# Expert tiles of a mixture of experts: adding DMAs two at a time within an expert, product tiles turned by DMA, down products two tiles later

### What is the reference?

```
x = x + tanh(g_xattn) * xattn(layernorm(x), ctx)            # mLSTM cells, 8 heads
xn = layernorm(x)
w  = softmax over the top 2 of xn @ gate_w (8 experts)
swiglu(x, w1, w2, w3) = (silu(x @ w1) * (x @ w2)) @ w3      # 256 -> 512 -> 256
out = x + tanh(g_ffn) * (sum over experts e of w[e] * swiglu_e(xn) + swiglu_shared(xn))
```

### Which lines change?

It acts on the expert stage and a little on the routing before it.

- TensorE no longer turns `hid`. ScalarE and VectorE write the two f16 halves straight from `hid` in SBUF into `hid_s` (128 x 1024 f16, two buffers, laid over the staging space of the weights), and SyncE turns both halves by one transposing DMA into `hid_x` (two buffers), on the queue that also loads `slot_xt`.
- The down product of tile k comes after the up products of tile k+2 (before, k+1), and takes PSUM banks 4 and 5 in turn; ScalarE's scaling moves with it.
- `added` becomes two semaphores, for even and odd tiles. GpSimd reads from a table `adds_before` how many adds of the other parity must have landed before add k: up to k-1 if tile k is the first of its expert or lies behind the last one, else up to k-3. ScalarE waits for add k-2 before it writes `y` of tile k.
- The weights and token numbers of a slot tile (`slot_meta`) are loaded by ScalarE's DMA queue, two tiles ahead, in place of SyncE's.
- VectorE works out the table with six more small operations; `hot` and `past` become bf16.

```diff
+        turning = stage[:].rearrange("p k n -> p (k n)").bitcast(F16).rearrange("p (k n) -> p k n", k=4)
+        hid_s = [turning[:, k] for k in range(2)]
+        hid_x = [turning[:, 2 + k].rearrange("p (c s) -> p c s", s=P) for k in range(2)]
...
             def load_rows(k, u, i):
                 wait_from(sp, up2, TT + k - 3)
+                sp.sem_inc(turn_order, 1)
                 sp.dma_start_transpose(slot_xt[:, u], slots_h[at(P * k, P), 0:2 * D]).then_inc(slot_xt_in[u], 16)
-                wait_from(sp, added, 16 * (k - 3))
-                sp.dma_start(slot_meta[:, u], slots[at(P * k, P), D:ROW // 2]).then_inc(slot_meta_in[u], 16)
+
+            def turn_hid(k, u):
+                sp.wait_ge(hid_lo, TT + k + 1)
+                sp.sem_inc(turn_order, 1)
+                if not isinstance(k, int) or k > 1:
+                    sp.wait_ge(down_done, TT + k - 1)
+                sp.sem_inc(turn_order, 1)
+                sp.dma_start_transpose(hid_x[u % 2], hid_s[u % 2]).then_inc(hid_turned[u % 2], 16)
 
             for k in range(4):
                 load_rows(k, k, 0)
             for n in (TT - 2, TT - 1):
                 store_shared(n, n % 2)
-            looped(sp, 4, 4, NT - 3, load_rows)
-            for k in range(NT - 3, NT):
-                load_rows(k, k % 4, k // 4)
-            sp.wait_ge(added, 16 * NT)
+
+            def turn_and_load(k, u, i):
+                turn_hid(k, u)
+                load_rows(k + 4, u, i + 1)
+
+            for k in range(4):
+                turn_and_load(k, k, 0)
+            looped(sp, 4, 4, NT - 7, turn_and_load)
+            for k in range(NT - 7, NT - 4):
+                turn_and_load(k, k % 4, k // 4)
+            for k in range(NT - 4, NT):
+                turn_hid(k, k)
+            for p in range(2):
+                sp.wait_ge(added[p], 16 * ((NT + 1 - p) // 2))
...
+            order.then(nc.gpsimd.iota(pairs_i[:], pattern=[[16, (NT + 1) // 2], [0, 2]], base=-16, channel_multiplier=0))
+            order.then(nc.gpsimd.tensor_copy(pairs_f[:], pairs_i[:]))
...
             def add_rows(k, u, i):
                 pool.wait_ge(ye_ready, k + 1)
-                wait_from(pool, added, 16 * k)
-
+                if not isinstance(k, int) or k > 2:
+                    earlier_adds = pool.value_load(adds_before[0:1, at(k)], min_val=16, max_val=16 * NT)
+                    pool.wait_ge(added[1 - u % 2], earlier_adds)
+                elif k > 0:
+                    pool.wait_ge(added[1 - u % 2], 16)
                 pool.sem_inc(add_turn, 1)
                 nc.gpsimd.indirect_dma_start(
                     out=out, out_offset=bass.IndirectOffsetOnAxis(
                         ap=slot_meta[:, u, E:E + 1], axis=0),
-                    in_=y[:, u % 2], in_offset=None, compute_op=ALU.add).then_inc(added, 16)
+                    in_=y[:, u % 2], in_offset=None, compute_op=ALU.add).then_inc(added[u % 2], 16)
...
+            def load_meta(k, u):
+                act.dma_start(slot_meta[:, u], slots[at(P * k, P), D:ROW // 2]).then_inc(slot_meta_in[u], 16)
+
+            def expert_y(k, u, i, ahead=True):
                 e = act.value_load(tile_e[0:1, at(k)], min_val=0, max_val=E - 1)
                 act.wait_ge(down_done, TT + k + 1)
                 act.wait_ge(slot_meta_in[u], 16 * i + 16)
                 if isinstance(k, int) and k < 2:
                     act.wait_ge(y_out[k], 16 * (TT // 2))
-                wait_from(act, added, 16 * (k - 1))
-                nc.scalar.activation(y[:, u % 2], ps[:, 5, 0:D], ACT.Copy,
+                if not isinstance(k, int) or k > 1:
+                    act.wait_ge(added[u % 2], 32 * i + 16 * (u // 2))
+                nc.scalar.activation(y[:, u % 2], ps[:, 4 + u % 2, 0:D], ACT.Copy,
                                      scale=slot_meta[:, u, 0:E].bitcast(F32)[:, at(e)]).then_inc(ye_ready, 1)
+                if ahead:
+                    load_meta(k + 2, (u + 2) % 4)
...
+            def split_high(k, u, i):
+                act.wait_ge(hid_ready, TT + k + 1)
+                if not isinstance(k, int) or k > 1:
+                    act.wait_ge(hid_turned[u % 2], 32 * i + 16 * (u // 2))
+                nc.scalar.activation(hid_s[u % 2][:, 0:HID], hid[:], ACT.Copy).then_inc(hid_hi, 1)
+
             def expert_step(k, u, i):
                 gate_silu(TT + k, u % 2)
-                if not isinstance(k, int) or k > 0:
-                    expert_y(k - 1, (u - 1) % 4, i if u else i - 1)
-                hid_high(TT + k, u % 2)
-
+                split_high(k, u, i)
+                if not isinstance(k, int) or k > 1:
+                    expert_y(k - 2, (u - 2) % 4, i if u > 1 else i - 1, True)
+
+            act.wait_ge(piece_lo, PIECES)
+            act.wait_ge(scattered, 16 * (TOP * TT + PADS))
+            for k in range(2):
+                load_meta(k, k)
             for k in range(4):
                 expert_step(k, k, 0)
             looped(act, 4, 4, NT - 3, expert_step)
             for k in range(NT - 3, NT):
                 expert_step(k, k % 4, k // 4)
-            expert_y(NT - 1, (NT - 1) % 4, (NT - 1) // 4)
+            for k in range(NT - 2, NT):
+                expert_y(k, k % 4, k // 4, False)
...
+                order.then(nc.vector.tensor_tensor(past[:], past[:], per_e[:, 0].unsqueeze(1).broadcast_to([P, NT, E]),
+                                                   ALU.mult))
+                order.then(nc.vector.tensor_reduce(first_f[:, 0], past[:], AX.X, ALU.add))
+                nc.vector.tensor_tensor(first_f[:, 1], first_f[:, 0], count_f[:], ALU.is_equal)
+                order.then(nc.vector.tensor_scalar(first_f[:, 2], count_f[:], per_e[:, 1, E - 1:E], None, ALU.is_ge))
+                order.then(nc.vector.tensor_tensor(first_f[:, 0], first_f[:, 1], first_f[:, 2], ALU.max))
+                nc.vector.scalar_tensor_tensor(adds_before[:], first_f[:, 0], 16.0, pairs_f[:, 1:NT + 1], ALU.mult,
+                                               ALU.add).then_inc(routed, 1)
...
-            def hid_product(n, p):
+            def hid_product(n, p, turned_by_pe=True):
                 dve.wait_ge(silu, n + 1)
                 dve.wait_ge(up2, n + 1)
-                wait_from(dve, hid_tr, n)
+                if turned_by_pe:
+                    wait_from(dve, hid_tr, n)
+                else:
+                    dve.wait_ge(hid_lo, n)
                 nc.vector.tensor_tensor(hid[:], act_g[:], ps[:, 2 + p], ALU.mult).then_inc(hid_ready, 1)
...
+            def split_low(k, u):
+                dve.wait_ge(hid_hi, TT + k + 1)
+                nc.vector.tensor_tensor(hid_s[u % 2][:, HID:2 * HID], hid[:], hid_s[u % 2][:, 0:HID],
+                                        ALU.subtract).then_inc(hid_lo, 1)
+
             def expert_step(k, u, i):
-                hid_product(TT + k, u % 2)
+                hid_product(TT + k, u % 2, isinstance(k, int) and k == 0)
+                split_low(k, u)
                 if isinstance(k, int) and k == 0:
                     shared_y(TT - 1, 1, (TT - 1) // 2)
-                hid_low(TT + k, u % 2)
...
-            def down(n, p, piece):
-                pe.wait_ge(hid_lo, n + 1)
+            def down(n, piece, h_t, bank=5):
                 terms = [(c, a, g) for c in range(KH) for a, g in SPLIT]
                 for k, (c, a, g) in enumerate(terms):
                     w = w16[:, at(piece + 2), g, D * c:D * (c + 1)].rearrange("p o n -> p (o n)")
-                    last = nc.tensor.matmul(ps[:, 5, 0:D], hid_t[:, a, P * c:P * (c + 1)], w,
+                    last = nc.tensor.matmul(ps[:, bank, 0:D], h_t[:, HID * a + P * c:HID * a + P * (c + 1)], w,
                                             start=k == 0, stop=k == len(terms) - 1)
                 last.then_inc(down_done, 1)
+
+            def down_shared(n):
+                pe.wait_ge(hid_lo, n + 1)
+                down(n, 0, hid_t[:].rearrange("p a n -> p (a n)"))
+
+            def down_expert(k, u, i, piece):
+                pe.wait_ge(hid_turned[u % 2], 32 * i + 16 * (u // 2) + 16)
+                wait_from(pe, ye_ready, k - 1)
+                down(TT + k, piece, hid_x[u % 2].rearrange("p c s -> p (c s)"), 4 + u % 2)
...
-                first, last = (isinstance(k, int) and k == n for n in (0, NT - 1))
-                own, before = pieces_of(u), None if first else pieces_of((u - 1) % 4)
-                up_expert(k, u, i, own)
-                if not last:
+                up_expert(k, u, i, pieces_of(u))
+                if not isinstance(k, int) or k < NT - 1:
                     load_expert(k + 1, (u + 1) % 4)
-                if first:
+                if isinstance(k, int) and k == 0:
                     pe.wait_ge(y_ready, TT - 1)
-                    down(TT - 1, 1, 0)
-                else:
-                    if isinstance(k, int) and k == 1:
+                    down_shared(TT - 1)
+                elif not isinstance(k, int) or k > 1:
```

(33 more changed lines are left out.)

### What did one profiled run look like?

How to read it: one execution, slowest core, us unless ns; L and a number is a source line. 1 busy time by engine, 2 the same in 40 slices (tenths; PEclk the granted TensorE clock), 3 DMA queues, 4 the chain that set the end, 5 groups by cost and what they waited for, 6 DMA issues and landing times. The chain is left out here.

```text
span 762.0 us, 18743 instructions
## 1 busy us (share of the span) xinstructions
PE 668.3 (88%) x5394; PEld 482.6 (63%) x5395; DVE 394.6 (52%) x920; ACT 319.5 (42%) x556; POOL 290.3 (38%) x291
## 2 busy tenths in 40 slices
PE   0682999999943999999999999999999999999992
PEld 0671999999942756666666666665666565556551
DVE  5885578777866869766654333332332222233220
ACT  0572444544416965555543333333333333333330
POOL 9100044444364001787775133333333333333332
PEclk9986999999975589999999999999999999999996
DMA  7896232223401013767743333443443433333342
GB/s 224 280 316 188 79 95 86 85 85 98 128 1 56 1 40 140 243 231 240 251 158 124 65 58 57 61 59 56 60 61 54 60 57 57 57 57 57 57 58 28
DMA packets 130668, 79.40 MB, mean 104 GB/s; under 512 B 55521, under 2 KB 123361, under 8 KB 130641
## 3 DMA queue, kind: packets, MB, share of 16 engines
q1 hardware_dynamic: 99184, 50.03, 23.9%
q0 software_dynamic: 14064, 20.45, 14.5%
q10 hardware_dynamic: 17392, 8.58, 4.0%
HBM read 36.30 MB, written 33.42 MB: 91 GB/s over the span
## 5 line engine op out<-in xcount | busy, mean ns | idle before, releaser
L1237 PE MATMUL ps<-w,slot_xt 128*128 x852 | 195.6, 379 | 9.9 <-DMA slot_xt<-slots 9.8
L513 POOL DMA_INDIRECT out_dram<-y,slot_meta x71 | 110.3, 1554 | 232.0 <-ACT y L649 136.1
L1016 DVE TENSOR_TENSOR hid_t<-ps,hid_t 128x512 f16<-128x512 f32 x103 | 71.1, 691 | 172.4 <-ACT hid_t L640 172.3
L1246 PE MATMUL ps<-w,hid_t 128*128 (+1 forms) x1236 | 153.3, 274 | 5.0 <-DVE hid_t L1016 4.2
L1237 PEld LDWEIGHTS ps<-w,slot_xt 128*128 128x128 f16 x852 | 83.3, 98 | 96.6 <-issue 13.3
L1246 PEld LDWEIGHTS ps<-w,hid_t 128*128 128x128 f16 x1236 | 118.5, 98 | 38.6 <-issue 13.4
L649 ACT ACTIVATE y<-ps,slot_meta 128x256 f32<-128x256 f32 x71 | 33.6, 473 | 190.6 <-DMA out_dram<-y,slot_meta 149.3
L1012 DVE TENSOR_TENSOR hid<-act_g,ps 128x512 f32<-128x512 f32 x103 | 70.6, 686 | 77.0 <-PE ps L1237 75.7
L494 POOL DMA_INDIRECT slots<-xr,slot_i x64 | 74.0, 1157 | 79.3 <-DVE slot_i L982 60.1
L1156 PE MATMUL ps<-v_ext,cmat 128*128 (+1 forms) x768 | 94.8, 275 | 0.5 <-DVE hbuf L828 0.5
L1156 PEld LDWEIGHTS ps<-v_ext,cmat 128*128 128x128 f32 x768 | 91.0, 192 | 0.6 <-issue 0.6
(11 more groups left out here) (185 smaller groups left out, 772.6 us busy)
## 6 DMA issues: line engine op xcount, KB each, us to landing
stage<-in_L_ffn_ew_dram SPq DMA_DIRECT2D x24, 512.0 KB, 3.6
qk_split<-split ACTq DMA_DIRECT2D x16, 512.0 KB, 5.0
qs<-qk_split SPq DMA_DIRECT2D x48, 128.0 KB
ks<-qk_split SPq DMA_DIRECT2D x48, 128.0 KB
xs<-in_x_dram SPq DMA_DIRECT2D x16, 256.0 KB, 3.6
c_raw<-in_ctx_dram SPq DMA_DIRECT2D x16, 256.0 KB, 4.9
out_dram<-y SPq DMA_DIRECT2D x32, 128.0 KB, 2.6
stage<-in_L_ffn_sw_dram SPq DMA_DIRECT2D x3, 512.0 KB, 4.6
```

The lines of the kernel that those rows point to most:

```text
L513: nc.gpsimd.indirect_dma_start(out=out, out_offset=bass.IndirectOffsetOnAxis(ap=slot_meta[:, u, E:E + 1], axis=0), in_=y[:, u % 2], in_off ...
L1016: nc.vector.tensor_tensor(hid_t[:, 1], ps[:, 4], hid_t[:, 0], ALU.subtract).then_inc(hid_lo, 1)
L1237: last = nc.tensor.matmul(ps[:, 2 * m + p], x_t[:, D * a + P * c:D * a + P * (c + 1)], w, start=k == 0, stop=k == len(terms) - 1)
L1246: last = nc.tensor.matmul(ps[:, 5, 0:D], hid_t[:, a, P * c:P * (c + 1)], w, start=k == 0, stop=k == len(terms) - 1)
```

### How long did it take before?

| quantity | value |
| --- | --- |
| time, median of 3 (lowest to highest) | 762.45 us (762.29 to 763.09) |
| the profiled execution, its time and its span | 763.76 us, 762.0 us |
| TensorE matmul busy, share of the span | 668.3 us, 88% |
| VectorE, ScalarE, GpSimd busy | 394.6, 319.5, 290.3 us |
| expert stage: start of the first up product | 419.46 us |
| expert stage: first and last adding DMA, start | 429.40 and 755.15 us |
| granted TensorE clock, mean of the span; from 500 to 720 us | 0.939; 1.00 |
| SyncE, issue of one load of `slot_xt` (a transposing DMA) | 1.20 us |
| DMA engines' busy share from 500 to 720 us | 0.38 to 0.42 |

### What happened to the run time?

The edit saved 5.6% of the run time.

The changed kernel took 719.87 us (median of 4, 718.42 to 721.4) against 762.77 us for the kernel before on the same chip (762.29 to 764.19). The ratio is 0.9435, 95% interval 0.941 to 0.946: 43 us, or 5.65%, faster.

A forecast was written before the change was run, and what follows sets the result against it. It took the adding DMAs to bound the kernel before and TensorE, at 3.89 us a tile, after. Stage start 419.5, last up product's end 694, then 10 and 7 give 711; allowances make 716 us, 706 to 748 at 8 in 10.

The forecast's parts named there:

- The pace before: Expert stage before: adding DMAs, 3.8 us to land, y written only after landing, set 4.65 us a tile; TensorE needs 4.33.
- The pace of the adds after: Expert stage: adds overlap within an expert, so an add and its y need about 5 us per two tiles.
- TensorE's time per tile: Expert stage: turning by DMA leaves TensorE 4.33 - 0.44 = 3.89 us a tile.
- The cost of turning by DMA: Expert stage: product tile takes 2.4 us to issue on SyncE, 4 to 5 us to landing; DMA engines some 80% busy.
- The rival of 5 us a tile for both transposing DMAs: Expert stage: transposing DMAs hold the queue, kernel about 785 us; no own chance, slower by over 0.2% got 0.11.
- The sum: Whole kernel: first up product at 419.5, 70 tiles of 3.89 us, last tile, add and end, plus allowances: 716 us.
- the forecast of the tail: Kernel's end: last tile's halves, DMA, down product and y take 10 us, add and end 7 us.
- the 4 us added for late loads and queueing: Whole kernel: allowance of 4 us on top of 711 us, beside 1 to 2 us for the table.

### Why was the prediction right?

**The main cause.** The adding DMAs, each of which waited for the landing of the one before, set 4.65 us a tile, while TensorE needed 4.33 to 4.34. The change shortened that chain to 3.89 us or less and also took 0.44 us a tile off TensorE, so that TensorE alone sets the pace, at 3.89 us. The pace is worth (4.654 - 3.888) x 70 = 53.6 us. Of that, 2.8 us went to a later start of the stage, and 5.8 us to its ends: before, 9.9 us to the first add and 6.9 us behind the last add's start lay outside the 70 steps, 16.8 us, and after it, 22.6 us from the last up product's start to the end. What is left, 45 us, is the difference of the spans, 762.0 and 717.1 us. (The stage is 70 steps and these ends, and not 71 times the pace: 71 x 4.65 would be 330 of its 343 us.) Neither half carries the whole gain by itself. With the adds alone let overlap, TensorE idled no more in the middle of the stage, a tile took 4.34 us, and the kernel was 2.64% faster than before (747.08 against 768.05 us on that chip). With the turning by DMA and the later down products alone, the adds still in single file, they started 4.70 us apart and the kernel was 0.68% slower (773.1 us). Both together are 5.65% faster. Work taken from TensorE was worth nothing until the chain of adds was out of the way, and then it came off each tile in full, 4.34 to 3.89 us.

**The pace before (right, with a detail misread).** The prediction put the chain on the adds, and that holds. It also said that the next tile's y is written only after the landing, as if y were a link of the chain. In the trace before, y written at 642.70 us goes out with the add at 648.01, and another add starts between them, at 643.36. y is written one add ahead; the chain there is landing, next add's issue, landing: 3.8 us to land and 0.8 us to the start of the next. The pace of 4.65 us is measured, so the sum did not suffer. GpSimd in the kernel before:

```profile
643.36 1.55 POOL L513 DMA_INDIRECT out_dram<-y,slot_meta  x1 [3.08 <-ACT y L649]
...
648.01 1.55 POOL L513 DMA_INDIRECT out_dram<-y,slot_meta  x1 [3.10 <-DMA out_dram<-y,slot_meta]
```

**The pace of the adds after (not tested).** The prediction put an add and its y at about 5 us per two tiles, once adds may overlap. The adds never had to go that fast: y comes every 3.89 us, and the adds start as far apart, so only a little of their landing overlaps. It was enough that an add no longer stood 0.8 us behind the landing of the one before. The adds that stay in single file, those of each expert's first tile, were to hide behind the two buffers of y; they do, as TensorE has no idle time from 480 to 680 us.

**TensorE's time per tile (right).** 4.33 - 0.44 = 3.89 us was forecast and 3.89 was measured over 70 tiles. It could be read off the trace before, since single tiles there already ran without a wait.

**The cost of turning by DMA (estimated too high, right in what followed).** SyncE's issue was put at 2.4 us, from the load of `slot_xt` at half the width; it took 1.23 us in most tiles. The landing was put at 4 to 5 us and took 3.5. So the margin was larger than stated, 1.7 us where 0.5 to 1.5 us were left by the estimate: the halves are ready 2.4 us after the up products, the turned tile lands about 6.1 us after them, and the down product starts 7.8 us after them. That margin comes from the second tile of delay: with the down products only one tile later the pace was 5.14 us, and that kernel took 805.31 us in one execution, 4.9% more than the kernel before. The DMA engines were foreseen at some 80% and were at 0.85 of the time. The rival of 5 us a tile for both transposing DMAs did not come about: SyncE issues both in 1.23 + 1.19 = 2.4 us, and a tile takes 3.89 us with both in it. The Trainium skill, page Advanced Engine Details and Errata, section X-Bar Transpose (TRN2), expects 350 to 400 GB/s of a transposing DMA. This case's trace does not agree, for transfers of 128 and 256 KB beside other DMAs: in 200 us SyncE's queue moved 20.20 MB in packets that took 53.5% of the 16 engines' time, 20.20 MB / 107 us = 189 GB/s. By the 350 GB/s of the Trainium skill it would be 57.7 us or 29% of the time, an estimate.

**The sum (716 us forecast, 719.87 measured; four small terms off).** The last up product was forecast to end at 694 us; it ended at 697.07, mostly because the stage began 2.8 us late, where 1 to 2 us had been added. Of this, 2.04 us are one wait in which TensorE stood for VectorE while that worked out the table. VectorE in the kernel after, by the timeline:

```profile
307.14 0.76 DVE L1041 TENSOR_TENSOR past<-past,per_e 128x568 bf16<-128x568 bf16 x1
...
309.64 0.27 DVE L1047 SCALAR_TENSOR_TENSOR adds_before<-first_f,pairs_f 128x71 int32<-128x71 f32 x1
309.83 0.68 DVE L1077 TENSOR_TENSOR hid_t<-ps,hid_t 128x512 f16<-128x512 f32 x1
```

and TensorE behind it:

```profile
310.56 1.48 PE L1311 MATMUL ps<-w,hid_t 128*128 128x256 f16 x12 [2.04 <-DVE hid_t L1077]
```

Six small operations, 2.8 us from first start to last end, stand ahead of the half that the shared expert's down product waits for. The kernel with the adds alone, which has the table too, shows the same wait, 2.05 us. From the last up product's end to the end of the span 17 us were forecast and 20.0 passed: the last adds, of tiles behind the last expert, are one at a time and start 4.4 to 4.5 us apart, which the forecast of the tail had left out. Against that, the 4 us added for late loads and queueing were not needed, as TensorE did not idle at all between 480 and 680 us. And the sum was one of the span, 717.1 us when measured, to which the run's time adds 2 us (719.19 us for this span). The errors cancelled in part, and the range of 706 to 748 us was much wider than they.

### What carries over to other kernels?

Where two limits lie close together, here 4.65 us of a DMA chain over 4.34 us of TensorE, lifting one is worth only the distance to the next, and easing the lower one first is worth nothing. Before moving a step from a compute engine to a DMA, work out from the trace when its input is ready and how long it takes to land, and move its consumer so far back that both fit: with one tile of delay this kernel was 4.9% slower than before the change, and with two the landing was hidden entirely. Small work put on an engine that is far from the limit on average still stops the critical engine if it stands ahead of something that one waits for.

### What did the runs show of the hardware?

- Twice the width did not double the issue of a transposing DMA on SyncE: 1.19 us for 128 KB from DRAM, 1.23 us for 256 KB from SBUF in most tiles (the source differs as well as the width).
- Both together moved 20.20 MB in packets that took 107 us of the 16 engines' time, 189 GB/s, and a load's landing rose only from 2.7 to 2.9 us as the engines' busy share went from 0.40 to 0.85.
- An indirect adding DMA of 128 rows landed in 3.8 us, median, both at a DMA share of 0.40 and at 0.72, where each waited for the one before it; in the kernel with the adds alone let overlap it landed in 4.1 us at a share of 0.43.
- VectorE's product over 128 x 568 elements took 0.76 us with bf16 in and out and one operand broadcast in f32, and a comparison of the same size took 0.74 us, both with f32 out (kernel before) and with bf16 out (kernel after).
